# A rope table in two float32r parts on GpSimd's queue, and two warm-ups as float32r matmuls in four row groups

### What is the reference?

```python
# x: (16, 512, 128) float32, 16 heads of 8
xq = einsum('bsh,oh->bso', x, wq); xk = ...; xv = ...
cos, sin = rope(512, 8)                       # 4 angles per position
xq, xk = apply_rope(xq, cos, sin), apply_rope(xk, cos, sin)
scores = einsum('bqhd,bkhd->bhqk', xq, xk) / sqrt(8)
out = einsum('bhqk,bkhd->bqhd', softmax(scores), xv)
x = layernorm(x + einsum('bso,ho->bsh', out, wo))
x = layernorm(x + einsum('bsi,oi->bso', x, sign(weight)))
```

### What was edited?

The table goes from three bf16 parts to two float32r parts of at most twelve significant bits, so from 36 rows of 768 bf16 to 24 rows of 768 four-byte elements. Its load is issued by GpSimd's queue behind two memsets, and no longer by the sync engine between `x_all` and `ident`. Its two matmuls take float32r operands. Two of the eleven leading warm-ups become two rounds of four float32r matmuls, each in 32 rows with 128 weight columns and 512 moving columns, each into a bank of its own.

```diff
-TABLE_ROWS = 3 * 3 * HD // 2
+TABLE_PARTS = 2
+TABLE_ROWS = TABLE_PARTS * 3 * HD // 2
...
-WARM, LIGHT_WARM, WARM_MORE, PAUSE = 11, 2, 2, 3
+WARM, QUARTERS, LIGHT_WARM, WARM_MORE, PAUSE = 9, 2, 2, 2, 3
...
-    for _ in range(3):
-        high = (rest.view(np.uint32) & np.uint32(0xFFFF0000)).view(np.float32)
+    for _ in range(TABLE_PARTS):
+        high = (rest.view(np.uint32) & np.uint32(0xFFFFF000)).view(np.float32)
...
-    return (table.view(np.uint32) >> 16).astype(np.uint16)
+    return table
...
-        table_rows = sb("table_rows", [TABLE_ROWS, SEQ + 2 * P], bf16)
+        warm_wide = sb("warm_wide", [P, SEQ], fp32r)
+        table_rows = sb("table_rows", [TABLE_ROWS, SEQ + 2 * P], fp32r)
...
-            sp.dma_start(table_rows[:, :], table.bitcast(bf16)).then_inc(table_in, 16)
...
+            def warm_quarters(times):
+                for n in range(times):
+                    for r in range(4):
+                        rows = slice(LIGHT * r, LIGHT * r + LIGHT)
+                        pe.matmul(banks[:, 4 + r, :], warm_wide[rows, 0:P], warm_wide[rows, :], start=True, stop=True)
...
             warm_up(WARM)
+            pe.wait_ge(warm_wide_set, 1)
+            warm_quarters(QUARTERS)
             light(LIGHT_WARM, 7)
             pe.wait_ge(table_in, 16)
             for swapped in range(2):
-                pe.matmul(banks[:, 3 + swapped, :], table_rows[:, SEQ + P * swapped:SEQ + P * swapped + P], table_rows[:, 0:SEQ],
+                pe.matmul(banks[:, 3 + swapped, :], table_rows[:, SEQ + P * swapped:SEQ + P * swapped + P].bitcast(fp32r), table_rows[:, 0:SEQ].bitcast(fp32r),
                           start=True, stop=True).then_inc(table_full, 1)
...
             pool.memset(warm[:, :].bitcast(fp32), 0.0).then_inc(warm_set, 1)
+            pool.memset(warm_wide[:, :].bitcast(fp32), 0.0).then_inc(warm_wide_set, 1)
+            pool.dma_start(table_rows[:, :], table).then_inc(table_in, 16)
```

More of the change, by code:

```diff
@@ L185, in rope_table @@
     pick = pick.reshape(3 * HD // 2, 2 * P)
-    table = np.concatenate([np.concatenate(parts), np.concatenate([pick] * 3)], axis=1)
-    return (table.view(np.uint32) >> 16).astype(np.uint16)
+    table = np.concatenate([np.concatenate(parts), np.concatenate([pick] * TABLE_PARTS)], axis=1)
+    return table
 def body(nc, x_t, wq_t, wk_t, wv_t, wo_t, wf, table, ident_in, y_out):
-    fp32, bf16 = mybir.dt.float32, mybir.dt.bfloat16
+    fp32, bf16, fp32r = mybir.dt.float32, mybir.dt.bfloat16, mybir.dt.float32r
     ACT = mybir.ActivationFunctionType
@@ L280, in body @@
         warm_set = sem("warm_set")
+        warm_wide_set = sem("warm_wide_set")
         qk_full = sem("qk_full")
```

### Where does the old version spend its time?

One profiled execution on the slowest core, in us unless ns is written; L12 is line 12 of the kernel. 1 busy time (PEld: TensorE's weight loads), 2 busy tenths in 40 slices (PEclk: granted clock), 3 DMA queues, 4 the chain that ended last, 5 costly groups with the idle time before them and its releaser, 6 DMA issues.

```text
span 120.9 us, 2425 instructions; the slowest of 8 cores (119.5 to 120.9 us)
## 1 busy us (share of the span) xinstructions
PE 113.2 (94%) x870; PEld 38.9 (32%) x870; DVE 93.8 (78%) x115; ACT 88.2 (73%) x185; POOL 42.0 (35%) x117
## 2 busy tenths in 40 slices
PE   6999899999999999998999999899999989999940
PEld 2254535523222232222322223322322232332530
DVE  6328953999999999998999999899899890350350
ACT  4032553353899999998899999889999888883451
POOL 1081799989620933310302112031030221006030
PEclk9999999999999999999999999999999999999997
DMA  3860144833865665942006006003200000000202
GB/s 89 216 234 0 43 98 109 220 57 116 157 168 148 213 179 119 238 110 76 7 5 170 14 5 167 14 5 104 75 5 11 3 5 5 1 5 0 87 0 87
DMA packets 10156, 10.18 MB, mean 84 GB/s; under 512 B 2300, under 2 KB 7712, under 8 KB 10144
## 3 DMA queue, kind: packets, MB, share of 16 engines
q1 hardware_dynamic: 9552, 9.46, 29.9%
q0 software_dynamic: 256, 0.26, 0.9%
q10 hardware_dynamic: 336, 0.30, 0.8%
HBM read 4.25 MB, written 4.72 MB: 74 GB/s over the span
## 4 chain that ended last, share of the span: by engine, by line
PE 83%; ACT 8%; DVE 5%; issue 1%; POOLq 1%; POOL 0%
PE banks L526 21%; PE banks L486 16%; PE banks L506 10%; PE banks L560 6%; PE banks L536 6%; ACT probs L750 5%; PE banks L603 4%; PE banks L619 4%; PE banks L614 3%; DVE neg_max L882 3%; PE banks L599 2%; PE banks L543 2%; PE banks L607 2%; PE banks L640 2%; PE banks L551 1%; PE banks L634 1%
## 5 line engine op out<-in xcount | busy, mean ns | idle before, releaser
L882 DVE TENSOR_REDUCE neg_max<-banks 128x2 f32<-128x1024 f32 x64 | 74.5, 1220 | 2.4 <-PE banks L506 2.2
L750 ACT ACTIVATE probs<-banks 128x512 f32<-128x512 f32 x128 | 68.4, 597 | 6.1 <-PE banks L486 4.1
L486 PE MATMUL banks<-qk_slot 64*128 64x512 bf16 x128 | 38.3, 382 | 1.3 <-ACT probs L750 1.3
L506 PE MATMUL banks<-qk_slot 64*128 64x512 bf16 x128 | 35.6, 382 | 0.3 <-DVE neg_max L882 0.2
L526 PE MATMUL banks<-probs,v_slot 128*32 128x256 f32 x400 | 31.3, 390 | 0.0
L1021 POOL CAST max_parts<-neg_max 128x8 bf16<-128x8 f32 x16 | 3.0, 189 | 48.6 <-DVE neg_max L882 48.5
L486 PEld LDWEIGHTS banks<-qk_slot 64*128 64x128 bf16 x128 | 8.7, 93 | 26.9 <-ACT probs L750 18.1
L526 PEld LDWEIGHTS banks<-probs,v_slot 128*32 128x32 f32 x400 | 8.2, 108 | 17.1 <-issue 9.7
L506 PEld LDWEIGHTS banks<-qk_slot 64*128 64x128 bf16 x128 | 6.8, 93 | 4.1 <-DVE neg_max L882 3.1
L536 PE MATMUL banks<-probs,v_slot 128*32 128x512 f32 x56 | 7.0, 601 | 0.0
L603 PE MATMUL banks<-warm 128*128 128x512 bf16 x13 | 5.5, 594 | 0.9 <-POOL warm L962 0.9
(11 more groups left out here) (95 smaller groups left out, 107.6 us busy)
## 6 DMA issues: line engine op xcount, KB each, us to landing
qk_slot<-qk_scr SPq DMA_DIRECT2D x12, 256.0 KB, 3.8
qk_scr<-parts SPq DMA_DIRECT2D x4, 384.0 KB, 4.4
qk_scr<-qk_slot SPq DMA_DIRECT2D x4, 256.0 KB, 4.2
qk_scr<-parts SPq DMA_DIRECT2D x4, 256.0 KB, 4.2
x_all<-x_t SPq DMA_DIRECT2D x2, 256.0 KB, 4.1
qk_scr<-parts SPq DMA_DIRECT2D x4, 128.0 KB, 3.9
qk_slot<-parts SPq DMA_DIRECT2D x15, 32.0 KB, 1.9
qk_slot<-parts POOLq DMA_DIRECT2D x8, 32.0 KB, 1.9
```

The lines of the kernel that those rows point to most:

```text
L486: pe.matmul(bank, qk_slot[rows, m, 1, u, P * c:P * c + P], qk_slot[rows, m, 0, u, :], start=True, stop=True).then_inc(t_full, 1)
L506: mm = pe.matmul(pair[:, h, :], qk_slot[rows, m, 0, u, P * c:P * c + P], qk_slot[rows, m, 1, u, :], start=True, stop=True)
L750: act.activation(probs[:, m % 2, c, u, h, :], next(shifted_banks), ACT.Exp, scale=SCALE).then_inc(p_ready, 1)
L882: dve.tensor_reduce(neg_max[:, n % 3, :, c], score_pair(step), AX.X, ALU.max, negate=True).then_inc(s_read, 1)
```

### What were the times without the change?

| what | value |
| --- | --- |
| measured time, median of 2 (lowest to highest) | 123.51 us (122.62 to 124.4) |
| the profiled execution's own time | 122.74 us |
| its span, slowest core (all cores) | 120.9 us (119.5 to 120.9) |
| TensorE busy | 113.2 us, 94% |
| VectorE, ScalarE, GpSimd busy | 93.8, 88.2, 42.0 us |
| share of TensorE in the chain that ended last | 83% |
| spans of cores 0 to 7 | 119.7, 120.8, 120.6, 120.9, 119.6, 119.5, 120.5, 120.9 us |
| `x_all` from HBM, 256 KB, issue to landing | 4.1 us (median of 2) |
| `qk_slot<-parts` by GpSimd's queue, 32 KB, issue to landing | 1.9 us (median of 8), each 0.5 us of GpSimd |
| `ident` from HBM, issued at 1.74 us, GpSimd waits for it until | 5.99 us |

### Did it help?

New time over old: 1.036, so slower.

The changed kernel took 127.95 us (median of 2, 127.92 to 127.99) against 123.51 us, a ratio of 1.036 with an interval of 1.018 to 1.054, which reaches below 2%. In a second measurement it took 127.55 us (median of 6, 123.67 to 128.51) against 123.27 us for the kernel before (17 executions). All executions are used in this part of the document, those in which one core is far behind the others included, since they are what the change brings; only two of 36 executions of the kernel before, at 136.7 and 137.0 us with two to four cores at 130 to 135 us, are set aside: no trace shows them.

What follows compares the result with a forecast made beforehand. TensorE was taken to bound the front on cores whose clock rises late. Removing 0.86 us of warm-ups and adding two rounds near 0.43 us each summed to 0 to +0.2 us: 123.5 us, range 122.2 to 124.9 us.

Steps and rivals of the forecast that it cites:

- TensorE bounds the front and a microsecond there is one at the end: Front, slowest core: TensorE never waits from 0.95 us until after the first scores; a microsecond there moves the end about one.
- the clock rises at some time before the table's matmuls whatever the warm-ups are: Front: clock has risen by the table pair; cores differ only in when, reaching the table at 5.40 to 6.69 us.
- the strongest way to the other side: Rounds: serial row groups or several float32r passes, about +1.1 us; with a late table about 1.5 us, 125.0 us.
- The row groups overlap, a round costs one warm-up and perhaps 0.1 us: Warm-up rounds: four row-group matmuls overlap, so each round takes 0.43 us, perhaps 0.1 us more for the weights.
- float32r passes once: Warm-up rounds: float32r matmuls need a single pass, a condition for a round costing 0.43 us.
- 0 to 0.2 us was forecast: Front: net cost of removing two warm-ups (0.86 us) and adding two rounds, 0 to +0.2 us.
- The table's pair: Front: the table's two matmuls stay near 0.54 us.
- The table lands in time on the slowest core: Table load: issued near 2 us, lands at 4 to 6 us, before 6.69 us, so the slowest core shouldn't wait.
- this costs the time nothing: Table load: core 5, whose clock rises earlier, may wait for the table, at no cost to the time.

### Why was the prediction wrong?

**The main cause.** In 6 of 8 executions of the changed kernel one to three of the eight cores kept TensorE at 1.2 GHz until about 17 us instead of rising to 2.4 GHz by about 7 us; one of these nine cores is traced, the other eight are told by the same long span at a granted clock of 0.99 to 1.00. Such a core ends near 126 us instead of 121 us, and the time is that of the slowest core: 127 to 128.5 us, against 123.7 and 123.8 us in the two executions without one. In one and the same execution the eight matmuls of the q projections took 3.41 us on core 0 and 1.73 us on core 3, the k projections 3.69 and 1.91 us. With nothing changed but the two light 32-row matmuls behind the row-group rounds, made full 128-row ones, no core of 96 came over 122.7 us and the time was 124.13 us, beside 7 of 48 cores and 127.55 us of the changed kernel on the same chip. So the loss is not in what the change added, but in what it did to the clock.

**TensorE bounds the front and a microsecond there is one at the end.** Right: in the changed kernel core 0 was 5.7 us behind core 3 at the end of the k projections and 5.1 us at the end of the span. That TensorE "never waits" there isn't quite so: on core 3 of the kernel before it waits 0.35 us for ScalarE at 12.2 us, and a wait of the same kind stands in the changed kernel.

**The step that failed: the clock rises at some time before the table's matmuls whatever the warm-ups are, so the front costs at most what its matmuls cost.** The prediction took the differences between cores (table at 5.40 us on core 5, 6.69 us on core 3) as the whole spread, and bounded the strongest way to the other side, eight serial matmuls and a late table, at 125.0 us. No term of it had a core that doesn't rise there, which cost 5 us. On core 0 of the changed kernel nine full warm-ups end at 4.97 us, and rounds, light pair, table pair, two warm-ups, eight float32 q matmuls and nearly all of the k matmuls run at the lower level, TensorE never waiting. The change moves the end of the full warm-ups from 5.82 us to 4.97 us, puts the rounds between them and the light pair, and gives the table's pair fewer rows (24 for 36) and more time (1.15 us at 1.2 GHz, where the bf16 pair took 0.96 us). Each half alone had such cores: 3 of 80 with the table's new way alone, told by their spans only, and 3 of 88 with the row-group rounds alone, two of them traced at 1.2 GHz to 17.1 us; together 9 of 64.

The Trainium skill, "TensorE: Matmul & The Clock Gate", in the section "Wait — 56ns, not 53.3ns?", gives matmuls of 512 columns as starting 426.7 ns apart cold and 215.7 ns apart warm; the trace agrees before the rise, with the weight loads of the warm-ups 0.43 us apart on core 0 of the changed kernel. Its section "Seeing it yourself" warns that the clock's events in a trace have been observed to be unreliable and aren't to be fully trusted. The trace agrees here: granted clock 1.00 on core 0 from 9 to 13 us, with float32 matmuls at half pace.

**The row groups overlap, a round costs one warm-up and perhaps 0.1 us.** Right in kind, a little low. That float32r passes once held: two such matmuls in all 128 rows took 0.85 us at 1.2 GHz. The rounds took 1.16 us on core 0 at 1.2 GHz, not the 3.4 us of eight serial matmuls; two warm-ups would have been 0.86 us. That is 0.3 us more for two, where 0 to 0.2 us was forecast. The table's pair was forecast at 0.54 us and took 0.66 us at 2.4 GHz, 0.1 us more.

**The table lands in time on the slowest core.** Mostly. It was issued at 1.32 us and took 3.8 to 5.4 us on the eight cores of the changed kernel, so it landed at 5.1 to 6.7 us, against the 4 to 6 us forecast. Core 1, whose clock rose early, waited 0.67 us. It was said that this costs the time nothing; it isn't quite so. With the table's way alone one core waited 1.17 us, its granted clock then fell to 0.50, and its span of 122.6 us was the longest of the eight; with one float32r matmul in all 128 rows in place of each four, a wait of 1.07 us went the same way, to 122.5 us. The Trainium skill, "DMA: Bandwidth & Descriptors", in "Anatomy of one DMA — SWDGE (gpsimd) path", fits a load by this queue as 2.0 us and the bytes at 436 GB/s; an estimate by that page for 73.7 KB is 2.2 us. The measured 3.8 to 5.4 us is about twice that and decides here, with the weights and `x_all` being loaded at the same time.

**What is left without a slow core.** The executions of the changed kernel with no core over 125 us took 123.67 and 123.84 us, about 0.5 us over the 123.27 us of the kernel before. The forecast of 123.5 us comes near these, and they are 2 of 8. Over all executions the cores that rose had a median span of 121.3 us, 0.7 us over the 120.6 us before, where 0 to 0.2 us was forecast; the rounds and the table's pair account for some 0.4 us of it, and the rest isn't apportioned. With no core missing the rise, in the kernel with full matmuls for the light ones, the time was 124.13 us, so the change is still no gain.

**What stays open.** Which property of the light work keeps the clock down isn't settled. Putting bf16 into the row groups still gave a core at 126 us in two of four executions, and so did one float32r matmul in all 128 rows in place of four. The light pair alone isn't enough: the kernel before has it behind eleven full warm-ups and had no core over 125 us in 272. Nor were the queue and the float32r form of the table tried apart. What is shown is that the stretch ahead of the rise decides, and that in the changed kernel full matmuls in place of the light pair end it. Why one core misses the rise and its neighbour with the same instructions doesn't stays open too.

### What carries over to other kernels?

Where a clock has to rise, the warm-up's contents are part of the kernel: here two light matmuls behind the row-group rounds cost nothing in their own time, but with them most executions lost up to 5 us to a core that missed the rise, and with full ones in their place none of twelve did. Read the fronts of all eight cores, compare the durations of equal matmuls on them, and judge such a change by the distribution of the spans over many executions: a chance of a seventh per core is most executions of an eight-core program. Be slow to trade warm-ups for anything else ahead of the rise: even float32r matmuls of all 128 rows in their place left cores near 126 us. That full matmuls in place of light ones help elsewhere isn't shown.

### What did the runs show of the hardware?

A core that missed the rise stayed at 1.2 GHz through some 8 us of further work with TensorE never idle, float32 projections in all 128 rows among it, and rose near 17 us (matmuls of the q projections 3.41 us in all, 1.73 us on a core that had risen); the four such cores that traces show (one of the changed kernel, two with the rounds alone, one with bf16 rounds) ended their k projections at 17.09 to 17.26 us. The other 60 cores in the eight traces had all risen by 6.9 us. The granted clock in the records of all four read 1.00 from 9 to 16.5 us. Waits of 1.17 and 1.07 us at 2.4 GHz were each followed by a fall to a granted clock of 0.50, which the records did show; 22 waits of 0.15 to 0.86 us at the same place weren't. Four float32r matmuls in the four row groups took 0.58 us together at 1.2 GHz (1.16 us for two rounds) and 0.34 us at 2.4 GHz (0.67 us for two, on core 1 with the rounds alone).
